# Inputs of a gated four-layer kernel regrouped: x and mask in one transfer, query weights second, fewer dummy products, a new order

### What does this kernel compute?

```python
x = x + tanh(g_xattn[0]) * L0_xattn(ln(x), ctx, mask)   # A0: 16 heads, norms of x and context, plus a gated feed-forward
x = x + tanh(g_ffn[0]) * L0_ffn(ln(x))                  # F0: top 1 of 8 experts
x = x + tanh(g_xattn[1]) * L1_xattn(ln(x), ctx)         # A1: one head, no weights
x = x + tanh(g_ffn[1]) * L1_ffn(ln(x))                  # F1: ternary weights, rows quantised to 8 bits
x = x + tanh(g_xattn[2]) * L2_xattn(ln(x), ctx)         # A2: 16 heads
x = x + tanh(g_ffn[2]) * L2_ffn(ln(x))                  # F2: top 4 of 16 experts and a shared one
x = x + tanh(g_xattn[3]) * L3_xattn(ln(x), ctx)         # A3: 16 heads
x = x + tanh(g_ffn[3]) * L3_ffn(ln(x))                  # F3: top 1 of four low-rank pairs and a base product

# L0_xattn, which the change begins with
xn, c = layer_norm(x, gamma), layer_norm(context, ctx_gamma)
q = (xn @ Wq).split_heads() * 64 ** -0.5
k, v = split(c @ Wkv)                                   # one key and one value head for all 16
sim = where(mask == 0, -inf, q @ k.T)
out = merge_heads(softmax(sim) @ v) @ Wout
h, gate = split(xn @ Wff1)
return out + silu(gate) * h @ Wff2
```

### What does the change do?

x and the mask become one pack ("rows", 333 words wide in each partition), laid out on the host, that goes by ScalarE's queue behind the base pack; the tiles x and mask_st become views of it. SyncE's queue then holds the context, the query weights and the rest of the weights as before. The counts of dummy products go from v0=2 k0=2 A0.xT:0=3 a0=5 to k0=1 a0=2. GpSimd waits for the base pack only where it reads it. ORDER is redone from its first line to its last; the parts below are its front and the stretch around F1's norm.

```diff
 ORDER = """
-cT d.cstats A0.stats:0 d.cstats d.cstats g.ctx d.ctx A0.stats:0 A0.stats:1 A0.stats:0 A0.stats:1 A0.rstd:0 A0.stats:1
-c.cT A0.rstd:1 A0.norm:0 A0.xT:0 A0.norm:1 v0 A0.cxT:0 d.masks k0 d.masks A0.xT:1 a0 c.k0 a2 c.a0 a1 c.a2 A0.s0:0 c.a1
-A0.cxT:1 a3 A0.m0:0 A0.s1:0 A0.e0:0 A0.s2:0 c.a3 A0.m1:0 A0.e0:0 A0.gate:0 A0.m2:0 A0.s3:0 d.masks A0.m1:0 A0.e2:0
-d.masks A0.gate:0 A0.m3:0 c.tanh A0.e1:0 A0.s0:1 d.centre c.v0 A0.i1:0 A0.s1:1 A0.e2:0 A0.i0:0 A0.m3:0 A0.n0:0 A0.m0:1
...
-A1.res:0 A1.rstd:1 A1.s:1 w3sim c.w2c A1.max:1 g.k2q1 c.w3sim A1.max:1 F1.stats:0 A1.exp:1 w3mid d.wq3 A1.scale:1
-A1.pT:1 d.t2 A1.cpT:1 F1.stats:0 c.w3mid F1.stats:0 k3 F1.norm:0 F1.rstd:0 A1.out:1 A1.scale:1 c.k3 w2b c.silu1
-A1.res:1 g.k3q0 F1.norm:0 F1.norm:0 F1.stats:1 g.k3q1 f3q0 F1.norm:0 F1.norm:0 F1.norm:0 g.k3q2 F1.stats:1 F1.xT:0
-F1.norm:1 f3q1 g.k3q3 F1.norm:1 F1.stats:1 c.f3q0 F1.rstd:1 w3a F1.cxT:0 c.f3q1 g.k2q2 F1.norm:1 F1.gu0:0 F1.norm:1
-F1.gu1:0 F1.norm:1 F1.tanh:0 g.k2q3 F1.norm:1 w3a f3q3 F1.silu:0 c.w3a F1.xT:1 c.w2b w3c F1.silu:0 F1.cxT:1 F1.gu0:1
-c.w3c F1.silu:0 F1.silu:0 F1.silu:0 F1.gu1:1 F1.tanh:1 F1.hT:0 F1.silu:1 w3b F1.chT:0 c.exp2 F1.silu:1 F1.out:0 w3b
...
+cT d.cstats d.cstats d.cstats g.ctx d.ctx k0 A0.stats:0 c.cT A0.stats:0 A0.stats:1 A0.stats:0 A0.stats:1 d.masks
+A0.rstd:0 v0 A0.stats:1 c.k0 d.masks A0.rstd:1 a0 d.masks A0.norm:0 g.picks A0.norm:1 a2 A0.xT:0 d.masks a3 A0.cxT:0
+c.tanh a1 c.a0 c.a3 A0.xT:1 A0.s0:0 c.a2 A0.cxT:1 c.a1 A0.s3:0 A0.m0:0 c.v0 A0.s2:0 A0.e0:0 A0.m3:0 A0.s1:0 A0.e0:0
+A0.m2:0 A0.m3:0 A0.gate:0 A0.e2:0 A0.m1:0 A0.s0:1 A0.e2:0 A0.m1:0 A0.up:0 A0.m0:1 A0.e1:0 A0.s1:1 A0.i2:0 A0.e3:0
...
+w2c A1.stats:1 A1.res:0 A1.rstd:1 A1.s:1 w3sim c.w2c A1.max:1 g.k2q3 c.w3sim A1.max:1 F1.stats:0 A1.exp:1 F1.stats:0
+F1.stats:0 A1.scale:1 A1.pT:1 F1.norm:0 F1.rstd:0 w3mid A1.cpT:1 F1.norm:0 A1.scale:1 k3 F1.norm:0 d.wq3 A1.out:1 c.k3
+w2b c.w3mid A1.res:1 g.k3q0 c.silu1 F1.norm:0 F1.stats:1 F1.stats:1 g.k3q1 F1.norm:0 f3q0 F1.norm:0 g.k3q2 F1.stats:1
+F1.norm:1 F1.xT:0 f3q1 F1.cxT:0 F1.rstd:1 c.f3q0 F1.norm:1 c.f3q1 F1.gu0:0 g.k3q3 F1.norm:1 F1.norm:1 F1.gu1:0
+F1.norm:1 F1.tanh:0 F1.norm:1 w3a F1.silu:0 F1.xT:1 w3a F1.cxT:1 F1.gu0:1 F1.silu:0 c.w3a F1.silu:0 F1.tanh:1 w3c
+d.biases F1.silu:0 F1.silu:0 F1.gu1:1 c.w3c d.t2 c.w2b F1.silu:1 F1.hT:0 w3b F1.silu:1 F1.chT:0 c.exp2 F1.silu:1
...
 ORDER = [(s.split(":")[0], int(s.split(":")[1]) if ":" in s else None) for s in ORDER]
 
 WARM = """
-cT=17 v0=2 k0=2 A0.xT:0=3 a0=5 F1.gu0:0=1 F1.gu1:0=1 F1.gu0:1=4 F1.gu1:1=2 w3b=3 F1.hT:1=3 A2.xT:0=1 F1.out:1=1 A2.s0:1=4 A2.pb:1=3
+cT=17 k0=1 a0=2 F1.gu0:0=1 F1.gu1:0=1 F1.gu0:1=4 F1.gu1:1=2 w3b=3 F1.hT:1=3 A2.xT:0=1 F1.out:1=1 A2.s0:1=4 A2.pb:1=3
 F2.sp0:1=1 F2.sp1:1=3 F3.downT:0=12 F3.out:0=8
 """.split()
 WARM = {(s.split(":")[0], int(s.split(":")[1]) if ":" in s else None): int(n) for s, n in (w.split("=") for w in WARM)}
@@ -186,6 +186,7 @@
 
 PACKS = {
     "base": [("ident", P, P), ("gates", P, 8), ("ln_gamma", P, 2), ("wk0", P, 2 * DH0), ("wv0", P, 2 * DH0)],
+    "rows": [("x", P, TILES * D), ("mask", P, CTX)],
     "wq0": [("wq0", P, 8 * D)],
     "ff0": [("wff1", P, 2 * FF0), ("wff2", P, 4 * D)],
     "wo0": [("wo0", P, 8 * D)],
@@ -202,7 +203,7 @@
 WIDTH = {k: sum(c for _, _, c in v) for k, v in PACKS.items()}
 
 
-def gated_flamingo(nc, x_in, ctx_in, ctxT_in, mask_in, packs, out):
+def gated_flamingo(nc, ctx_in, ctxT_in, packs, out):
     with ExitStack() as stack:
         def sb(name, shape, dt=F32):
             return stack.enter_context(nc.sbuf_tensor(name, shape, dt))
@@ -246,7 +247,7 @@
         sim_s = sb("sim_s", [PROJ, 1])
 
 
-        mask_st = sb("mask_st", [P, CTX], I32)
+        mask_st = W["mask"].bitcast(I32)
         ctx = sb("ctx", [CTX, D])
         ctxT = sb("ctxT", [D, CTX])
         mask_rows = sb("mask_rows", [P, HB, CTX], BF16)
@@ -270,7 +271,7 @@
         B23 = {k: sb("B" + k[1], [P, NCH, D]) for k in ("A2", "A3")}
 
 
-        x = sb("x", [P, TILES, D])
+        x = W["x"].rearrange("p (t d) -> p t d", d=D)
         y = sb("y", [P, TILES, D])
         stat = sb("stat", [P, TILES, 6])
         mv = sb("mv", [P, TILES, 2])
@@ -330,7 +331,7 @@
             "nmax_F0", "below_ready", "expsum_F3", "pick_ready",
             "hq_ready", "comb_ready", "proj_squared", "ss_ready", "rn_ready", "logits_ready", "centre_ready", "wq3_centred", "sim_norms", "dm_ready",
             "weights_summed", "sim_squared", "sim_scaled", "biases_scaled", "temp_capped")}
-        s_x_loaded, s_c_loaded, s_ct_loaded, s_m_loaded = (sem(n + "_loaded") for n in ("x", "ctx", "ctxT", "mask"))
+        s_c_loaded, s_ct_loaded = (sem(n + "_loaded") for n in ("ctx", "ctxT"))
         s_stored, s_tg = sem("stored"), sem("tanh_gates")
         s_ident_b, s_pick_row, s_spread2 = sem("ident_b_ready"), sem("pick_row_ready"), sem("spread2_ready")
         s_dve, s_temp, s_quant, s_half = sem("dve_step"), sem("temp_exp"), sem("ternary_ready"), sem("half_ready")
@@ -397,9 +398,7 @@
         def _(sp):
             full, free, drained, wait, new = helpers(sp)
             sp.dma_start(ctx[:, :], ctx_in).then_inc(s_c_loaded, 16)
-            sp.dma_start(x[:, :, :], x_in.rearrange("(t p) d -> p t d", p=P)).then_inc(s_x_loaded, 16)
-            sp.dma_start(mask_st[:, :], mask_in).then_inc(s_m_loaded, 16)
-            for pack in list(PACKS)[1:]:
+            for pack in list(PACKS)[2:]:
                 sp.dma_start(W["pack_" + pack], packs[pack]).then_inc(loaded[pack], 16)
                 if pack == "top1b":
                     sp.dma_start(ctxT[:, :], ctxT_in).then_inc(s_ct_loaded, 16)
@@ -1147,7 +1146,8 @@
                     stages[f"c.w{k[1]}{group}"] = partial(c_fold_values, k, group)
             for j in range(3):
                 stages[f"F2.t{j}"] = partial(c_f2_tanh, j)
-            act.dma_start(W["pack_base"], packs["base"]).then_inc(loaded["base"], 16)
+            for pack in list(PACKS)[:2]:
+                act.dma_start(W["pack_" + pack], packs[pack]).then_inc(loaded[pack], 16)
             if new(s_ones, 1):
                 act.wait_ge(s_ones, 1)
             act.activation(first_exp[:, :], ones_b[:, 0:1], Exp)
@@ -1189,10 +1189,14 @@
 
             def low_identity():
 
+                if new(loaded["base"], 16):
+                    pool.wait_ge(loaded["base"], 16)
                 pool.tensor_copy(ident_b[:, :], ident).then_inc(s_ident_b, 1)
 
             def picks():
 
+                if new(loaded["base"], 16):
+                    pool.wait_ge(loaded["base"], 16)
                 pool.tensor_copy(pick_row[:, :, :], W["ident"][:, 0:E0].unsqueeze(2).broadcast_to([P, E0, P]))\
                     .then_inc(s_pick_row, 1)
 
@@ -1219,7 +1223,6 @@
                 pool.memset(tile[:, :], 0.0).then_inc(s_padding, 1)
             pool.memset(comb[:, :, :, :], 0.0).then_inc(s_padding, 1)
             pool.memset(dm[:, :, :], 0.0).then_inc(s_padding, 1)
-            pool.wait_ge(loaded["base"], 16)
             stages = {k + ".rstd": partial(row_rstd, k) for k in BLOCKS}
             stages |= {f"{k}.n{q}": partial(normalise, k, q) for k in ("A0", "A2", "A3") for q in NORMED_BY_POOL}
             stages |= {f"g.{k}q{q}": partial(spread_heads, k, q) for k in kept for q in range(QUARTERS)}
@@ -1277,8 +1280,8 @@
 
             def masks():
 
-                if new(s_m_loaded, 16):
-                    dve.wait_ge(s_m_loaded, 16)
+                if new(loaded["rows"], 16):
+                    dve.wait_ge(loaded["rows"], 16)
                 inc(dve.tensor_scalar(mask_rows[:, :, :], mask_st[:, :].unsqueeze(1).broadcast_to([P, HB, CTX]),
                                       0.0, MASKED / P, ALU.is_equal, ALU.mult), "mask_ready")
                 n = link(dve.tensor_scalar(seen[:, :], mask_st[:, :], 0.0, None, ALU.not_equal))
@@ -1384,8 +1387,8 @@
             def stats(k, t):
 
                 if k == "A0":
-                    if new(s_x_loaded, 16):
-                        dve.wait_ge(s_x_loaded, 16)
+                    if new(loaded["rows"], 16):
+                        dve.wait_ge(loaded["rows"], 16)
                 else:
                     before = BLOCKS[BLOCKS.index(k) - 1]
                     drained(before + ".out", t)
@@ -1831,20 +1834,21 @@
     g["temp"] = _columns(a["L3_ffn_temp"], PROJ)
     g["wu"] = _rows(np.concatenate([a[f"L3_ffn_Wu{i}"].T for i in range(4)], axis=0))
 
-    shared = {"w_" + pack: _pack(parts, g) for pack, parts in PACKS.items()}
+    shared = {"w_" + pack: _pack(parts, g) for pack, parts in PACKS.items() if pack != "rows"}
     per_core = []
     for c in range(NCORES):
         b, part = divmod(c, SHARE)
-        per_core.append({"x": np.ascontiguousarray(a["x"][b, part * ROWS:(part + 1) * ROWS]),
+        rows = a["x"][b, part * ROWS:(part + 1) * ROWS].reshape(TILES, P, D).transpose(1, 0, 2)
+        mask = np.ascontiguousarray(_columns(a["mask_BxS2_ik0"][b])).astype(np.int32).view(np.float32)
```

(49 more changed lines are left out.)

19 lines of the change are left out of this document (added).

### What did one profiled run look like?

The page is one execution under the profiler, slowest core; times in us unless marked ns, Lnnn a source line. Parts: engine busy times, 40 slices in busy tenths (PEclk is TensorE's granted clock), DMA queues, the critical chain, the costliest instruction groups (busy, mean ns, idle before and its releaser), DMA issues.

```text
span 123.6 us, 2481 instructions; the slowest of 8 cores (121.5 to 123.6 us)
## 1 busy us (share of the span) xinstructions
...
## 2 busy tenths in 40 slices
...
DMA packets 2389, 8.14 MB, mean 66 GB/s; under 512 B 507, under 2 KB 1224, under 8 KB 1992
## 3 DMA queue, kind: packets, MB, share of 16 engines
...
## 4 chain that ended last, share of the span: by engine, by line
PE 59%; DVE 26%; issue 4%; DMA 3%; ACT 2%; POOL 2%; POOLq 0%; SPq 0%; ACTq 0%; DVEq 0%
PE psum_S L421 23%; PE psum_O L421 18%; PE psum_T L421 8%; PE psum_T L429 5%; DVE mx L1460 5%; DMA x<-in_x 3%; PE psum_X L421 3%; DVE pr L1473 3%; DVE hT L1662 2%; DVE rs L1481 2%; DVE x L1434 2%; DVE pr L1493 1%; POOL rstd L1170 1%; DVE th L1651 1%; PE psum_T L741 1%
## 5 line engine op out<-in xcount | busy, mean ns | idle before, releaser
L1170 POOL TENSOR_TENSOR rstd<-ve,half 128x1 f32<-128x1 f32 x16 | 9.1, 569 | 45.4 <-DVE ve L1400 45.4
L1188 POOL TENSOR_TENSOR pr<-pr,ri 128x308 f32<-128x308 f32 x18 | 12.5, 708 | 25.5 <-DVE ri L1486 25.4
L1460 DVE TENSOR_REDUCE mx<-psum_S 128x4 f32<-128x308 f32 x24 | 11.0, 470 | 8.0 <-PE psum_S L421 7.9
L421 PE MATMUL psum_O<-B,pT 128*128 128x128 f32 (+1 forms) x120 | 16.2, 277 | 0.0
L421 PE MATMUL psum_S<-xT,pack_top 128*128 128x128 f32 x120 | 15.5, 278 | 0.0
L421 PEld LDWEIGHTS psum_O<-B,pT 128*128 128x128 f32 (+1 forms) x120 | 14.7, 192 | 0.1
L421 PEld LDWEIGHTS psum_S<-xT,pack_top 128*128 128x128 f32 x120 | 14.4, 192 | 0.0
L1025 ACT ACTIVATE pT<-psum_T 128x512 f32<-128x512 f32 (+1 forms) x18 | 9.2, 528 | 4.7 <-PE psum_T L429 4.7
L1017 ACT ACTIVATE pr<-psum_S,mx 128x77 f32<-128x77 f32 x32 | 10.1, 333 | 1.6 <-DVE mx L1460 1.6
L421 PE MATMUL psum_S<-A,xT 128*128 128x308 f32 x32 | 10.2, 428 | 0.4 <-ACT xT L998 0.4
L429 PE MATMUL psum_T<-pack_base,pr 128*128 128x128 f32 (+1 forms) x60 | 9.3, 278 | 1.2 <-DVE pr L1493 0.6
...
## 6 DMA issues: line engine op xcount, KB each, us to landing
...
pack_wq<-in_w_wq SPq DMA_DIRECT2D x1, 512.0 KB, 6.6
pack_wo<-in_w_wo SPq DMA_DIRECT2D x1, 512.0 KB, 9.5
```

The lines of the kernel that those rows point to most:

```text
L421: return pe.matmul(out, stationary, moving, start=start, stop=stop, skip_group_check=True)
L1170: inc(pool.tensor_tensor(rstd[:, t:t + 1], ve[:, t:t + 1], half[:, :], ALU.pow), "rstd_ready")
L1188: inc(pool.tensor_tensor(p, p, inv, ALU.mult), f"normed_{k}_pool")
L1460: last = dve.tensor_reduce(mx[:, t, heads], s, AX.X, ALU.max, negate=True)
```

### How fast was the old version?

| what | value |
|---|---|
| time, median of 3 runs | 125.4 us (125.1 to 125.91) |
| profiled execution: its own time | 125.4 us |
| profiled execution: span of its slowest core | 123.6 us |
| spans of the 8 cores | 121.5 to 123.6 us |
| busy in the span | PE 90%, PEld 78%, DVE 69%, ACT 55%, POOL 30% |
| chain that ended last | PE 59%, DVE 26%, issue 4%, DMA 3%, ACT 2%, POOL 2% |
| PE busy, 15 to 50 us | 35.0 us |
| PE busy, 50 to 70, 70 to 90, 90 to 123 us | 17.59, 18.80, 27.77 us |
| context landed, x landed | 3.24, 4.70 us |
| base pack: issued, to landing | 0.75 us, 3.0 us |

### What was predicted before the run?

The prediction took the first 13 us as bound by a latency chain, then TensorE; 3.1 us gained at the folds, worth 1.6 to 3.1 us by pace, was summed as 2.2 us less: 123.2 us, range 121.7 to 125.0.

### Did it help?

Change in run time: -1.1%.

The changed kernel takes 123.97 us (median of 18 runs, 123.11 to 125.06) where the kernel before takes 125.25 us (18 runs): ratio 0.9887, 95% interval [0.9862, 0.9912], so 1.1% or 1.3 to 1.4 us less. Ratios here leave out disturbed executions and medians do not, so a median can lie a little off its ratio. The profiled execution took 124.96 us, with spans of 119.6 to 123.2 us over the cores; the page is that of core 0.

The account below looks back on a forecast made before the run.

Parts of the forecast that it names:

- What comes off the front comes off the end, 2.2 us: First 13 us: TensorE is busy without a pause to 50 us, so the front's saving reaches the end, 2.2 us less.
- The nine dummies: Before k0, v0, the first turn of x and a0: nine dummy products of 0.21 to 0.25 us go, 1.9 us.
- The give-back: Folds: if TensorE's pace rises at the same moment, near 13 us, the 3.1 us gained are worth some 1.6 us.
- strongest way to the slower side: Front and F1: gaps from fewer dummies, slow pace into the scores, F1's reordered norm loses more; then about 126.8 us.
- The query weights were put at 7.0 us: Front: issued second at 1.2 us, without short rows ahead, they land at 7.0 us instead of about 8.75.
- The rest of the order moves by tenths either way: Order apart from the front's booked terms: claimed to shift the time only by tenths of a us, either way.

### Why the prediction came near, and where it was wrong

The measured gain, 123.97 against 125.25 us, has one main cause, and it is not the one that the prediction built on. **The new order in the stretch of F0, A1 and F1 made the kernel faster**: put alone into the kernel before it gave a ratio of 0.9913 [0.9871, 0.9955], 124.01 against 125.19 us, while everything new in the front, without it, gave 0.9956 [0.9898, 1.0013]. These two intervals overlap, but the traces say the same: from A1's last residual (the addition of a block's output to x) to F1's first, every core whose clock held took 9.33 to 9.35 us with the old order and 8.37 to 8.39 us with the new one, in every kernel that was profiled. What the front gained by its transfers and its order was lost again in good part: by the fewer dummy products, and by one VectorE instruction that became slow.

- **"What comes off the front comes off the end, 2.2 us" missed by size.** The prediction let the folds (the first products with the query weights) start 3.5 us earlier and took 2.2 us of it through to the end. Everything new in the front, alone, brought 0.4%, some 0.5 us, and the interval includes zero. The chain of waits did lead from the folds through TensorE to the end, but the start of the folds was not what counted. The time is set by the latest of eight cores, and in the slowest core of the changed kernel the folds started 2.24 us earlier than in the slowest core before, and A0's first residual only 0.2 us earlier (30.7 against 30.9 us): the rest was spent largely on slow products.

- **A loss behind the front was not foreseen.** A VectorE instruction of 32x4 numbers that prepares F3 took 0.20 us before and 3.25 us in five of the eight cores of the changed kernel, the three slowest among them; it lies on the chain that ended last, and F0's second residual follows the first 0.9 us later there than in the three cores where it took 2.33 us. In the slowest core it ended at 51.09 us, and a GpSimd copy of 1.03 us beside it at 51.08. In the two runs with the old front and the new order behind it, where another GpSimd stage stands in the place of that copy, it took 1.61 or 1.62 us and no core lost the 0.9 us. That the copy holds the instruction up fits all of this; the changed kernel with the copy elsewhere was not tried.

- **The nine dummies were booked as 1.9 us of gain, and their removal is a cost.** Alone, in the kernel before, it made the time 0.7% longer (ratio 1.0072 [1.0043, 1.0102]), and putting the old counts back into the changed kernel made it 122.60 instead of 123.58 us on the same chip. In the kernel before the dummies did delay the folds: without them these began at 8.4 to 9.8 us instead of 9.9 to 11.0, and the kernel was still slower. In the changed kernel they stand where TensorE waits for the query weights in any case. With the old counts there, seven cores of eight did the first eight folds in 1.21 to 1.29 us; with the new ones six of eight took 1.84 to 2.39 us. In the slowest core of the changed kernel TensorE sat idle for 2.28 us, the granted clock fell from 1.00 (2.4 GHz) to 0.50 (1.2 GHz), and sixteen folds took 4.65 us, the first eight of them 2.39; with 11 dummies filling the wait the first eight took 1.21 to 1.28 us in every core. The Trainium skill, "TensorE: Matmul & The Clock Gate", section "HAM oscillation — how this bites in real kernels", describes a case of this kind: in a wait for a transfer the clock is throttled again, and the products behind it start slow. The trace agrees for five cores of the changed kernel, which waited 0.68 to 2.28 us for the query weights while the granted clock fell. A sixth fell with no such wait right ahead of the folds, and in the last two the pace was slow before the wait began: the two dummies ahead of it took 0.63 us instead of 0.38, with the clock recorded as 1.00. So the dummies did two things, keep a pace that had risen and let it rise in time. Part of what their removal cost in the kernel before came later and is not explained: its latest core lost 1.1 us more in F1, where the clock fell a second time.

- **The give-back was seen, and put at the wrong place.** The prediction took 3.1 us of earlier start down to 2.2 us because the folds might run at the slow pace until the same moment, about 13 us. The runs show that the moment isn't fixed: it moves with what TensorE did ahead of it. The slow pace lasted to nearly 15 us in the slowest core of the changed kernel, and it was gone ahead of the folds in all cores when 11 dummies stood there. The prediction's strongest way to the slower side, gaps that let the slow pace last into the scores, is what happened in the slowest core's front; it wasn't enough to undo the gain from behind.

- **The query weights were put at 7.0 us, and landed at 8.6 us in the slowest core (1.22 + 7.40), about where they landed before (8.75 us).** They were issued 0.9 us earlier, but the time from issue to landing did not shrink: 5.5 to 7.7 us over the cores, 5.0 to 7.6 before. Taking the short rows of x and mask from ahead of them did not help; these now travel at the same time by ScalarE's queue, and the larger transfers issued right behind them cost about 1 us: with those held back the landing took 4.8 to 6.1 us. What the rest of the time goes to was not tried. The Trainium skill, "DMA: Bandwidth & Descriptors", section "Issuing engines are not separate DMA queues", says that transfers from all issuing engines run on the same 16 DMA engines and interleave; the trace agrees for x, which on ScalarE's queue took 5.7 to 7.9 us to land instead of 2.4 to 3.5.

- **"The rest of the order moves by tenths either way" was wrong in the step that mattered.** The new order of F0, A1 and F1 alone moved the time by 0.9%, 1.2 us between the medians, and the whole new order behind the front by 0.7% (ratio 0.9934 [0.9897, 0.9972]). The old order had VectorE wait for A1's last residual and only then reduce and scale F1's first tile; it also waited 0.66 us for GpSimd's rstd. In the new order the reduction fills the wait for TensorE. From that residual to F1's first product with the gate one core took 5.14 us in both kernels with the old order that were looked at and 3.81 to 3.82 us in three with the new one. The prediction did note that VectorE carries the chain there, and feared a loss; it never laid the old and new order of that stretch side by side.

- **Why the total was still close.** The gain booked for the front (2.2 us) was too large by about 1.7 us, and the gain behind it, 0.8 to 1.1 us by the two ratios, was booked as zero. Two errors of opposite sign left the forecast of 123.2 us 0.8 us below the measured 123.97; that it came so near is in part luck.

- **What is not settled.** Why the two writes of F1's scaled rows (xhq) take half as long in the new order was not tried. What the dummies are worth in the changed kernel is known only roughly: with the old counts the ratio to the kernel before was 0.9795 [0.9743, 0.9847], with 11 dummies ahead of the folds, where no core was slow either, 0.9887 [0.984, 0.9933], and with the new counts 0.9883 [0.9829, 0.9937]; with the 11 dummies the VectorE instruction took 3.25 us in six cores, with the old counts in two, and whether that is the difference is open. That the part of the front without the dummies would bring some 1.4% is worked out (0.9795 with the old counts in the whole change, divided by 0.9934 for the new order behind the front alone, from two chips), not measured.
